# A perceiver layer without the idle TensorE products of its drain

## What was changed

`keep_busy` and its five calls are taken out: 2 products before `l_av(p14)`, 6 before `f_inputs(p15)`, 7 before `rank(2)`, 7 before `rank(3)` and 24 between `rank(3)` and the experts. The 20 products of the setup stay. No other instruction is changed.

```diff
-            def keep_busy(n, stage, name, g):
-
-                bank, _ = chunk(stage, name, g)
-                for _ in range(n):
-                    mm(bank[:, 0:P], ident[:], ident[:], start=True, stop=True)
...
             r_gate(p11)
-            keep_busy(2, LB, ("heads", 0), p14)
             l_av(p14, 0)
...
             f_down(p14)
-            keep_busy(6, F, "h", p15)
             f_inputs(p15)
...
             r_gate(p14)
-            keep_busy(7, R, ("rank", 2), 0)
             rank(2)
             r_inputs(p15)
             r_gate(p15)
-            keep_busy(7, R, ("rank", 3), 0)
             rank(3)
-            keep_busy(24, E, ("hB", 0), 0)
```

## The computation

```python
x = x + xattn(_layernorm(x), ctx_1024, ...)
x = x + attn(_layernorm(x), ...)          # linear attention, then gelu feed-forward
x = x + ffn(_layernorm(x), ...)

def ffn(x, gate_w, gate_b, expert_bias, w1, b1, w2, b2):
    gate_logits = jnp.einsum('bsd,ed->bse', x, gate_w) + gate_b + expert_bias
    top_idx = jnp.argmax(gate_logits, axis=-1)
    out = jnp.zeros_like(x)
    for e in range(NUM_EXPERTS):
        mask = (top_idx == e)[..., None].astype(x.dtype)
        h = jax.nn.relu(jnp.einsum('bsd,df->bsf', x, w1[e]) + b1[e])
        y = jnp.einsum('bsf,fd->bsd', h, w2[e]) + b2[e]
        out = out + mask * y
    return out
```

## Where the time went without the edit

| what | before |
| --- | --- |
| time, median of 3 (lowest to highest) | 555.46 us (552.84 to 555.97) |
| profiled execution: its time | 555.22 us |
| profiled execution: its span | 553.4 us |
| mean granted TensorE clock of the span | 0.974 |
| TensorE busy | 516.6 us (93%), 6108 matmul passes |
| VectorE busy | 393.7 us (71%) |
| ScalarE busy | 334.9 us (61%) |
| GpSimd busy | 130.6 us (24%) |
| idle products of `keep_busy` (L714) | 92 passes, two for each product |

### Its profile

One profiled execution on the slowest core, in us unless ns is written; L12 is line 12 of the kernel. 1 busy time (PEld: TensorE's weight loads), 2 busy tenths in 40 slices (PEclk: granted clock), 3 DMA queues, 4 the chain that ended last, 5 costly groups with the idle time before them and its releaser, 6 DMA issues.

```text
span 553.4 us, 17296 instructions
## 1 busy us (share of the span) xinstructions
PE 516.6 (93%) x6108; PEld 458.7 (83%) x6108; DVE 393.7 (71%) x1319; ACT 334.9 (61%) x633; POOL 130.6 (24%) x210
## 2 busy tenths in 40 slices
PE   6578899999999999999999999999999899888995
PEld 5566677898989898989898898889898788778994
DVE  2255766876787778778877887697758778764763
ACT  1426547746975787489648775867595593204662
POOL 5100211212131212121211211121301123542544
PEclk9779999999999999999999999999999999888998
DMA  7912302202030202022002200220001503313430
GB/s 237 319 47 83 92 1 87 88 2 87 2 89 3 87 16 72 0 86 68 17 0 86 86 0 5 80 86 3 1 1 38 157 12 116 125 59 90 106 91 15
DMA packets 37486, 36.54 MB, mean 66 GB/s; under 512 B 2514, under 2 KB 33545, under 8 KB 37432
## 3 DMA queue, kind: packets, MB, share of 16 engines
q1 hardware_dynamic: 35712, 32.49, 20.2%
q0 software_dynamic: 1632, 3.30, 2.1%
q10 hardware_dynamic: 88, 0.03, 0.0%
HBM read 15.81 MB, written 20.46 MB: 66 GB/s over the span
## 4 chain that ended last, share of the span: by engine, by line
PE 82%; DVE 6%; SPq 4%; DMA 2%; issue 2%; ACT 2%; POOL 1%; POOLq 0%; DVEq 0%
PE bank L559 14%; PE bank L561 12%; PE bank L560 12%; PE bank L628 10%; PE bank L610 6%; PE bank L619 5%; PE bank L910 4%; PE bank L917 3%; PE bank L682 3%; PE bank L666 3%; PE bank L700 3%; PE bank L693 2%; PE bank L553 2%; DMA ctx_in<-in_ctx_dram 1%; SPq L421 1%
## 5 line engine op out<-in xcount | busy, mean ns | idle before, releaser
L1000 ACT ACTIVATE t_hi<-bank 128x512 fp32r<-128x512 f32 x64 | 37.7, 598 | 57.0 <-PE bank L561 55.8
L1295 DVE SCALAR_TENSOR_TENSOR qk_t<-bank,l_parts 128x512 f32<-128x512 f32 x64 | 43.6, 687 | 21.7 <-ACT l_parts L1035 21.1
L1288 DVE TENSOR_TENSOR t_lo<-bank,t_hi 128x512 fp32r<-128x512 f32 x64 | 43.1, 689 | 20.7 <-ACT t_hi L1000 19.7
L1304 DVE TENSOR_SCALAR clipped<-bank 128x512 f32<-128x512 f32 x64 | 43.8, 685 | 16.2 <-PE bank L561 15.8
L989 ACT ACTIVATE x_parts<-bank 128x512 f32<-128x512 f32 x64 | 37.2, 593 | 25.4 <-PE bank L561 25.4
L1031 ACT ACTIVATE l_parts<-bank 128x512 f32<-128x512 f32 x64 | 38.1, 595 | 17.8 <-PE bank L561 16.0
L559 PE MATMUL bank<-lat_hi,absorbed_lo 128*128 128x256 f32 x128 | 41.2, 322 | 6.8 <-DVE t_lo L1288 4.6
L610 PE MATMUL bank<-x_parts 128*64 128x65 f32 x1024 | 43.7, 227 | 2.6 <-DVE o_x L1322 2.5
L610 PEld LDWEIGHTS bank<-x_parts 128*64 128x64 f32 x1024 | 35.0, 137 | 11.6 <-DVE o_x L1322 3.5
L1035 ACT ACTIVATE l_parts<-l_parts 128x512 f32<-128x512 f32 x64 | 40.4, 631 | 2.0
L1025 ACT ACTIVATE x_parts<-clipped 128x512 f32<-128x512 f32 x64 | 39.4, 626 | 3.5 <-DVE clipped L1304 3.4
(11 more groups left out here) (216 smaller groups left out, 1469.3 us busy)
## 6 DMA issues: line engine op xcount, KB each, us to landing
slots_dram<-empty_record SPq DMA_DIRECT2D x16, 1028.0 KB, 6.0
ctx_in<-in_ctx_dram SPq DMA_DIRECT2D x16, 128.0 KB, 2.2
qk_t<-in_L_ffn_w_dram SPq DMA_DIRECT2D x1, 2048.0 KB, 12.2
l_parts<-slots_dram SPq DMA_DIRECT2D x23, 64.5 KB, 2.0
o_l<-slots_dram SPq DMA_DIRECT2D x23, 64.0 KB
records<-in_x_dram SPq DMA_DIRECT2D x1, 896.0 KB, 9.6
qk_t<-in_L_xattn_Wq_dram SPq DMA_DIRECT2D x1, 512.0 KB, 6.8
qk_t<-in_L_xattn_Wkv_dram SPq DMA_DIRECT2D x1, 512.0 KB, 8.5
```

Of the source, the lines that this page charges most:

```text
L1288: V.tensor_tensor(t_lo[:, 2 * k:2 * k + 2, :], bank[:].rearrange("p (m t) -> p m t", m=2), t_hi[:, 2 * k:2 * k + 2, :].bitcast(F32), ALU.s ...
L1295: V.scalar_tensor_tensor(out=qk_t[:, 2 * k:2 * k + 2, :].rearrange("p a b -> p (a b)"), in0=bank[:], scalar=0.0, in1=phi_exp[:, k % 2, :], ...
L1304: V.tensor_scalar(clipped[:, n % 2, :], bank[:], -CLIP / SCALE, CLIP / SCALE, ALU.max, ALU.min).then_inc(drained, 1)
```

## Measured

About level: a run takes 0.34% more time than it did.

| what | before | after |
| --- | --- | --- |
| median of 20 runs each (lowest to highest) | 554.32 us (552.15 to 556.69) | 555.81 us (553.91 to 558.17) |
| ratio to before, 95% interval | | 1.0034 [1.0018, 1.0050] |
| profiled execution: its time, its span | 555.22 us, 553.4 us | 557.48 us, 555.7 us |
| mean granted TensorE clock of that span | 0.974 | 0.961 |
| TensorE busy, passes | 516.6 us, 6108 | 506.9 us, 6016 |

The change makes the kernel slower by 0.34%, 1.9 us of 554.32: small, clear of noise, and within the 0.5% that the forecast held likeliest. The ratio is that of the means, 556.12 and 554.24 us; the medians lie 1.5 us apart. Three of 35 executions of the kernel before in the first round of experiments took 818 to 1233 us; ratios and intervals leave them out.

A forecast was written before the change was run, and what follows sets the result against it. At the drain's end routing's dependency chain was taken to bound the kernel, then TensorE in the experts once it starts. Terms -0.5 + 0.9 + 0.3 + 0.8 = +1.5 us gave 557.0 us, range 553.5 to 560.5.

The forecast's parts named there:

- the 0.5% that the forecast held likeliest: Whole kernel: time within 0.5% of before, chance 0.60, against 0.08 for faster and 0.32 for slower.
- The last tile's first feed-forward layer runs at half clock: f_up(p15), on the chain: without the six products the clock falls 2 to 3 us earlier, costing about 0.9 us.
- The scatters on GpSimd bind: Before the experts: rank(2) starts 1.8 us earlier, but the scatters share GpSimd, so only some 0.5 us is gained (-0.5).
- the +0.3 for small products at half clock: Small transposes, gates and ranks in the drain run at half clock, adding about 0.3 us.
- The experts start at half clock: Start of experts: at half clock instead of falling 0.7 us later, back at the same time or later; about 0.8 us lost.
- a new half-clock stretch near 460: At l_av(p14), without its two idle products: could cost 2 us more; not in the sum.

## Review

### Why the prediction came out right, and where its sum did not

**The main cause of the measured loss is the six idle products before the last tile's feed-forward.** The change took 46 idle products from the drain, in groups of two, six, seven, seven and 24, and the kernel went from 554.32 to 555.81 us, ratio 1.0034 [1.0018, 1.0050]. With the six kept and all 40 others out it took 553.75 us against 554.20, ratio 0.9998 [0.9984, 1.0013]. With only the two kept it took 556.92 us against 554.20, ratio 1.0053 [1.0037, 1.0070]. Over all eight ways to take out the two, the six and the 38 later ones, the six are worth 0.31% (1.7 us, give or take 0.8), the two 0.02% and the 38 0.05%, each of these known to some 0.14%.

The mechanism is TensorE's clock. Ahead of the last tile's feed-forward TensorE has about 2 us without work. With the six in it, it idles 0.25 and 0.23 us around 1.60 us of products; without them 2.09 us in one piece. Then the granted clock goes from 1.0 (2.4 GHz) to 0.5 (1.2 GHz) sooner: 3.1 to 9.3 us behind the transpose that opens this feed-forward in the five profiles with the six, 0.0 to 2.8 us behind it in the five without. Both layers of that feed-forward lie on the chain that makes the last tile's expert choice. Each takes 1.13 us at full clock and 2.05 us at half. From that transpose to the start of the gate behind the second layer 5.30 us pass in the mean of five profiles with the six, and 6.19 us in the mean of five without. That is 0.9 us of the 1.7, and at the low end of its uncertainty.

The rest most likely lies in executions that were timed but not profiled. With the six alone out, four of 12 runs had a mean clock of 0.974 to 0.977 and took 553.6 to 554.4 us, eight had 0.971 or 0.972 and took 555.0 to 556.5; the profile is of one of the four. Within one kernel 0.001 of mean clock goes with 0.3 us, and taking out the six lowers the mean clock by some 0.005: by estimate from these 1.5 us. Which products ran slow in those runs is not shown.

The Trainium skill, "TensorE: Matmul & The Clock Gate", "What's actually happening", says that the slow clock is the default state and that activity releases it. The traces agree: nothing changed but idle products, and the clock of the chained products behind them did. It says too that how many products run slow at a kernel's start differs between runs of one kernel. Here the same shows in the drain: the second layer took 1.13 us in three profiles with the six and 2.05 us in two.

**Point by point.**

- *Verdict and size.* Forecast was 557.0 us, a sum of +1.5 us on the 555.46 then known, and within 0.5% in the likeliest case; measured +1.9 us by the ratio, from 554.32 to 555.81 us. Right.
- *The last tile's first feed-forward layer runs at half clock, about 0.9 us more.* Right in its cause, and this carried the forecast. In both profiles of the changed kernel it took 2.04 us against 1.13. But the fall is not so fixed: in three other kernels without the six it came behind that layer.
- *The scatters on GpSimd bind, so only 0.5 us of the products' place in the order comes back.* The step failed. What releases the experts is VectorE's last routing number: ScalarE starts 3.67, 3.66 and 3.66 us behind it in three traces (before, after, and with the 38 alone out). With the products gone GpSimd did not bind: its last scatter waited 1.22 us for its row numbers. Only at the second expert tile, read back behind that scatter, did its path come last, in two of ten profiles: by 0.3 us before, and by 0.74 us with the 38 kept and the two and the six out, where the scatter took 3.55 us to land against 2.89. The ranks, freed from the seven and seven, did gain 0.61 us between the gate before them and the last rank, but that rank at half clock and VectorE behind it then gave 0.59 back. So the -0.5, and the +0.3 for small products at half clock, come to 0 together where they stood for -0.2. With the 38 alone out the kernel took 554.21 us against 554.16, ratio 1.0001 [0.9980, 1.0021].
- *The experts start at half clock, 0.8 us lost.* Failed. From the first expert transpose to the third 5.26 us pass before, 5.19 us after and 5.27 us with the 38 alone out. Before, the clock fell 0.8 us behind the start and came back at 504.5; after, it was low from the start and came back at 506.1, 3.5 us behind a start that itself was 2.35 us later. No gain of the 24 products is seen: without them alone 554.31 us against 554.16, ratio 1.0004 [0.9983, 1.0025].
- *Without the two idle products before the last but one tile's attention step, a new half-clock stretch near 460 could cost 2 us.* It is in both profiles of the changed kernel and costs 1.58 us there, but not in the profiles of three other kernels without the two, where the same 64 products took 1.16 or 1.17 us after the same 1.5 us idle. Both executions that show it were 1.7 and 2.1 us above their kernel's median. Up to that stretch the five executions ran the same instructions, so the later products cannot be its cause: two of five is how often it was met. In the comparison of all eight ways the two are worth 0.02%, and the mean clock is 0.961 both over the 28 runs of the changed kernel and over the six with the two put back, so this stretch is not the main part of the 1.9 us. How often it occurs over many runs stays open.

So the sum was near for a mixed reason, and in part by luck: one right term of 0.9 us, others that are nothing (-0.5 + 0.3 and +0.8), and a loss of the six that the timed runs put somewhat higher than the one layer. The 0.8 us wrongly given to the experts stood in for most of that difference.

### What to carry to other kernels

Here idle products paid only just ahead of chained TensorE work, in a gap that would otherwise be long: six products of 1.6 us were worth 1.7 us, and 40 others nothing that the runs can see. Mean clock is not time between kernels: with 38 products out the mean granted clock went from 0.978 to 0.965 and the time stayed, for the slow stretch lay where TensorE had little to do. Between runs of one kernel it does say which executions are slow, so look there first whether the profiled one is typical. And where the clock decides, one profile is one execution: take out each group alone and in combination, and time them, before a stretch in a single trace is called the cause.

### What the runs showed of the hardware that I had not expected

- The same instructions after the same gap met either clock. The 64 products of one attention step, 1.5 us behind the last work, took 1.16 or 1.17 us in three kernels' profiles and 2.00 and 2.01 us in the two of the changed kernel.
- In the changed kernel's profile the clock held at half for 27 us (478.8 to 506.1): 15 us with scattered products, 9 us with none and the first 3.5 us of the experts. Most of it cost no time.
- Between the last routing number and the first expert work 3.66 us pass in which, idle products aside, TensorE, ScalarE and VectorE run nothing: by the kernel's order the toll for six numbers read into registers, larger than any effect of this change. It is 3.65 to 3.67 us in all ten profiles.
